# Three token streams instead of two in a coupled feed-forward, with the output gate in the turning matrix

### What is the reference?

```python
gf = global_net(mean over tokens of x)          # one number
out = x
for _ in range(3):
    h = gelu(out @ w1 + b1)
    h = gelu(h @ w2 + b2)
    h = gelu(h @ w3 + b3)
    tf = sigmoid(h @ w4 + b4)
    coupling = 0.1 + adaptive_range * (0.7 * gf + 0.3 * tf - 0.5) * 2.0
    out = out + coupling * twist(out)            # twist: swaps halves, signs
# around it:
x = x + gb * out       # then layer norm, and the attention of layer 2
```

### Which lines change?

The 2048 tokens are three streams, of 768, 768 and 512, each as two parts of 384, 384 and 256 tokens. A stream has two PSUM banks in which all four layers stand in turn: layers 1 and 4 in both, layer 2 in the first, layer 3 in the second. The calls on TensorE, ScalarE and VectorE stand in a new, fully written-out order. The context network's products and the two small products for the values of layer 2 have other banks, and the residual products of chunks 0 and 1 are called in the first and second cycle. `stay_warm(6, 2)` goes. The gate `gb` is no longer multiplied into the state on VectorE (`scale_state`, `last_step`): it stands on the diagonal of the matrix with which the state is turned, and the third cycle has the form of the others. After the feed-forward, the norms and the jobs for queries and keys are called in another order, and the small Exp on `warm` stands behind the first residual norm.

```diff
-        a1 = scores[:, 0, :].rearrange("p (r u t) -> p r u t", r=2, u=2)
-        th = scores[:, 1, :].rearrange("p (r u t) -> p r u t", r=2, u=2)
-        gain = band[:, 2:4, :].rearrange("p b t -> p (b t)").bitcast(F32).rearrange("p (r u t) -> p r u t", r=2, u=2)
-        a2 = sb("a2", [P, 2, C])
-        a3 = sb("a3", [2 * H3, 2, C])
+        a1 = scores[:, 0, :]
+        th = scores[:, 1, :]
+        gain = band[:, 2:4, :].rearrange("p b t -> p (b t)").bitcast(F32)
+        STREAM_START = (0, 768, 1536)
+        STREAM_WIDTH = (384, 384, 256)
+        STREAM_BANK = ((0, 1), (2, 3), (6, 7))
+        STREAMS = len(STREAM_START)
+        a2 = sb("a2", [P, STREAMS, max(STREAM_WIDTH)])
+        a3 = sb("a3", [2 * H3, STREAMS, max(STREAM_WIDTH)])
...
-        CONTEXT_BANK = 7
-        WVP_BANK = 1
+        CONTEXT_BANK = 5
+        WVP_BANK = 4
+        FIRST_LN_BANK = (0, 7, 6, 7)
...
-        def chunk_of(r, u):
-            return 2 * (1 - r) + u
+        def part(r, u):
+            a = STREAM_START[r] + u * STREAM_WIDTH[r]
+            return slice(a, a + STREAM_WIDTH[r])
+
+        def chunks_of(r, u):
+            return range(part(r, u).start // C, (part(r, u).stop - 1) // C + 1)
+
+        def stream_psum(r, u):
+            return bank[STREAM_BANK[r][u]][:, 0:STREAM_WIDTH[r]]
...
-                for r in (1, 0):
+                for r in range(STREAMS):
                     for u in range(2):
                         sp.wait_ge(y_ready[r], (cyc - 1) * 2 + (u + 1))
-                        swap_halves(cyc, chunk_of(r, u))
+                        swap_halves(cyc, part(r, u), swap_ready[r][u])
...
-                nc.scalar.activation(a1[:, r, u, :], bank[2 * r + u], ACT.Gelu, bias=cb1[:, :])\
+                nc.scalar.activation(a1[:, part(r, u)], stream_psum(r, u), ACT.Gelu, bias=cb1[:, :])\
...
+            gelu1(0, 0, 0)
+            gelu1(0, 1, 0)
             gelu1(1, 1, 0)
-            gelu1(0, 0, 0)
+            fetch_side(T + 3)
+            gelu2(0, 0)
             gelu2(1, 0)
-            fetch_side(T + 3)
-            act.wait_ge(gc_psum, 1)
-            nc.scalar.activation(g_a1[:, :], bank[CONTEXT_BANK][0:H2, 0:1], ACT.Gelu, bias=gb1s[:, :], scale=1.0 / S)\
-              .then_inc(gc_ready, 1)
+            context_gelu(0)
+            gelu1(2, 0, 0)
+            gelu3(0, 0)
+            context_gelu(1)
             gelu3(1, 0)
-            act.wait_ge(gc_psum, 2)
-            nc.scalar.activation(g_a2[:, :], bank[CONTEXT_BANK][0:H3, 0:1], ACT.Gelu, bias=gb2s[:, :])\
-              .then_inc(gc_ready, 1)
-            gelu1(0, 1, 0)
-            act.wait_ge(gc_psum, 3)
-            nc.scalar.activation(g_th[:, :], bank[CONTEXT_BANK][:, 0:1], ACT.Tanh, bias=gb3h[:, :], scale=0.5)\
-              .then_inc(gc_ready, 1)
-            tanh_z(1, 0)
-            gelu2(0, 0)
-            gelu3(0, 0)
+            gelu1(2, 1, 0)
+            context_tanh()
+            tanh_z(0, 0, 0)
+            tanh_z(0, 1, 0)
+            gelu2(2, 0)
+            tanh_z(1, 0, 0)
+            gelu3(2, 0)
+            tanh_z(1, 1, 0)
+            gelu1(0, 0, 1)
+            gelu1(0, 1, 1)
+            tanh_z(2, 0, 0)
+            tanh_z(2, 1, 0)
...
+            gelu1(1, 0, 1)
...
+            gelu2(2, 2)
+            gelu3(2, 2)
+            tanh_z(2, 0, 2)
+            tanh_z(2, 1, 2)
...
-            nc.scalar.activation(warm[:, :], ones[:, 0:1], ACT.Exp)
...
             residual_norm(0)
+            nc.scalar.activation(warm[:, :], ones[:, 0:1], ACT.Exp)
+            residual_norm(1)
             first_norm_affine(0)
-            residual_norm(1)
+            first_norm_affine(1)
             fetch_kv(0)
-            first_norm_affine(1)
-            for n in (1, 2):
-                fetch_kv(n)
+            fetch_kv(1)
+            fetch_kv(2)
             first_norm_affine(2)
             first_norm_affine(3)
             fetch_scores(0, 0, 0)
-            for n in (3, 4):
-                fetch_kv(n)
+            fetch_kv(3)
+            fetch_kv(4)
+            fetch_kv(5)
             fetch_scores(0, 0, 1)
-            for n in (5, 6):
-                fetch_kv(n)
+            fetch_kv(6)
...
-                nc.vector.tensor_tensor(last_step[:, :], step_signed[:, :], gb0_col[:, :], ALU.mult)
+                nc.vector.tensor_scalar(gate_diag[:, :], ident[:, :], gb0_col[:, :], None, ALU.mult)
...
+            def state(i, t):
+                return ybuf[:, i % CYCLES, t]
+
+            def couple(r, u, cyc):
+                t = part(r, u)
                 dve.wait_ge(th_ready[r], cyc * 2 + (u + 1))
-                dve.wait_ge(swap_ready[n], 32 * (cyc + 1))
-                return nc.vector.scalar_tensor_tensor(out=gain[:, r, u, :], in0=th[:, r, u, :], scalar=cpl_a[:, :],
-                                                      in1=vT[:, n * C:(n + 1) * C], op0=ALU.add, op1=ALU.mult)
-
-            def state(i, k):
-                return ybuf[:, i, k * C:(k + 1) * C]
-
-            def couple(r, u, cyc):
-                k = chunk_of(r, u)
-                link(coupled(r, u, cyc))
-                nc.vector.scalar_tensor_tensor(out=state(cyc + 1, k), in0=gain[:, r, u, :], scalar=step_signed[:, :],
-                                               in1=state(cyc, k), op0=ALU.mult, op1=ALU.add).then_inc(y_ready[r], 1)
...
-            def scale_state(r):
-                dve.wait_ge(y_ready[r], 2 * (CYCLES - 1))
-                for u in range(2):
-                    n = chunk_of(r, u)
-                    nc.vector.tensor_scalar(state(0, n), state(CYCLES - 1, n), gb0_col[:, :], None, ALU.mult)\
-                      .then_inc(scaled_ready, 1)
...
-            def last_gain(g):
-                r, u = 1 - g // 2, g % 2
-                link(coupled(r, u, CYCLES - 1))
-                dve.wait_ge(scaled_ready, g + 1)
-                nc.vector.scalar_tensor_tensor(out=state(0, g), in0=gain[:, r, u, :], scalar=last_step[:, :],
-                                               in1=state(0, g), op0=ALU.mult, op1=ALU.add).then_inc(gain_ready, 1)
...
-            last_gain(0)
-            last_gain(1)
+            couple(0, 0, 0)
+            couple(0, 1, 0)
+            couple(1, 0, 0)
+            couple(1, 1, 0)
+            couple(2, 0, 0)
+            couple(2, 1, 0)
+            couple(0, 0, 1)
+            couple(0, 1, 1)
+            value_weights()
+            couple(1, 0, 1)
+            couple(1, 1, 1)
+            couple(2, 0, 1)
+            couple(2, 1, 1)
+            couple(0, 0, 2)
+            couple(0, 1, 2)
+            couple(1, 0, 2)
             residual_stats(0)
+            couple(1, 1, 2)
             residual_stats(1)
-            last_gain(2)
-            last_gain(3)
+            couple(2, 0, 2)
+            couple(2, 1, 2)
             residual_stats(2)
             residual_stats(3)
...
             pe.wait_ge(ffn_w_ready, 1)
             def layer1(r, u, cyc):
-                k = chunk_of(r, u)
-                if cyc == 0:
-                    pe.wait_ge(side_ready, FETCHED0 + (k + 1))
+                t = part(r, u)
+                if cyc > 0:
+                    pe.wait_ge(y_ready[r], (cyc - 1) * 2 + (u + 1))
+                elif t.stop > S - P:
+                    pe.wait_ge(side_ready, FETCHED0 + G)
+                elif t.stop > S - C:
+                    pe.wait_ge(early_affine, 1)
                 else:
-                    pe.wait_ge(y_ready[r], (cyc - 1) * 2 + (u + 1))
-                mm(bank[2 * r + u], w1s[:, :],
-                   ybuf[:, bass.ds(cyc, 1), k * C:(k + 1) * C].rearrange("p a t -> p (a t)"),
-                   start=True, stop=True).then_inc(h1_psum[r], 1)
+                    pe.wait_ge(side_ready, FETCHED0 + chunks_of(r, u)[-1] + 1)
+                mm(stream_psum(r, u), w1s[:, :], ybuf[:, cyc, t], start=True, stop=True).then_inc(h1_psum[r], 1)
 
             def layer2(r, cyc):
+                pe.wait_ge(h1_ready[r], cyc * 2 + 2)
                 for u in range(2):
-                    pe.wait_ge(h1_ready[r], cyc * 2 + (u + 1))
-                    last = mm(bank[4 + r][u * H2:(u + 1) * H2, :], w2s[:, :], a1[:, r, u, :], start=True, stop=True)
+                    last = mm(stream_psum(r, 0)[u * H2:(u + 1) * H2, :], w2s[:, :], a1[:, part(r, u)], start=True, stop=True)
                 last.then_inc(h2_psum[r], 1)
 
             def layer3(r, cyc):
                 pe.wait_ge(h2_ready[r], cyc + 1)
-                mm(bank[4 + r][0:2 * H3, :], w3s[:, :], a2[:, r, :], start=True, stop=True).then_inc(h3_psum[r], 1)
+                mm(stream_psum(r, 1)[0:2 * H3, :], w3s[:, :], a2[:, r, 0:STREAM_WIDTH[r]],
+                   start=True, stop=True).then_inc(h3_psum[r], 1)
 
             def layer4(r, cyc):
                 pe.wait_ge(h3_ready[r], cyc + 1)
                 for u in range(2):
-                    mm(bank[(6, 2)[r] + u], w4b[u * H3:(u + 1) * H3, :], a3[u * H3:(u + 1) * H3, r, :],
```

(309 more changed lines are left out.)

### What did one profiled run look like?

How to read it: one execution, slowest core, us unless ns; L and a number is a source line. 1 busy time by engine, 2 the same in 40 slices (tenths; PEclk the granted TensorE clock), 3 DMA queues, 4 the chain that set the end, 5 groups by cost and what they waited for, 6 DMA issues and landing times.

```text
span 358.5 us, 5724 instructions
## 1 busy us (share of the span) xinstructions
PE 341.8 (95%) x2031; PEld 244.0 (68%) x2031; DVE 280.4 (78%) x626; ACT 225.3 (63%) x323; POOL 59.9 (17%) x104
## 2 busy tenths in 40 slices
PE   7989899999999889989989999999999999999996
PEld 7756667877795223653657777777777779866555
DVE  3679988678773437697999999899989998548763
ACT  2344233343235766575898888888888888555462
POOL 3115010001010000260022202322422232001000
PEclk9999999999999999999999999999999999999999
DMA  7500000011100325000000000000000000000102
GB/s 210 131 1 3 2 1 3 0 29 31 31 0 3 87 59 117 0 3 0 0 2 1 2 0 0 0 0 0 0 0 0 0 2 0 2 1 2 29 29 60
DMA packets 11880, 7.53 MB, mean 21 GB/s; under 512 B 4426, under 2 KB 10195, under 8 KB 11859
## 3 DMA queue, kind: packets, MB, share of 16 engines
q1 hardware_dynamic: 11280, 7.25, 7.9%
q10 hardware_dynamic: 578, 0.00, 0.1%
HBM read 3.05 MB, written 1.05 MB: 11 GB/s over the span
## 4 chain that ended last, share of the span: by engine, by line
PE 83%; DVE 8%; ACT 7%; issue 1%; POOL 0%; POOLq 0%
PE b L1633 15%; PE sc L1613 13%; PE turn L1624 7%; PE b L1390 7%; PE sc L1365 6%; PE sc L1454 3%; PE sc L1673 3%; PE turn L1690 2%; PE b L1690 2%; PE sc L1293 2%; PE turn L1377 2%; DVE mx L948 2%; PE b L1377 2%; PE turn L1466 1%; PE turn L1335 1%; PE turn L1461 1%
## 5 line engine op out<-in xcount | busy, mean ns | idle before, releaser
L1633 PE MATMUL b<-v,pT 128*128 128x128 f32 x512 | 62.5, 275 | 0.0
L1633 PEld LDWEIGHTS b<-v,pT 128*128 128x128 f32 x512 | 59.8, 192 | 0.6 <-issue 0.5
L1113 DVE TENSOR_SCALAR band<-scores 128x2048 uint8<-128x2048 f32 (+1 forms) x51 | 56.9, 1171 | 0.9 <-ACT scores L690 0.9
L1613 PE MATMUL sc<-ybuf,qbuf 128*128 128x512 f32 x120 | 54.0, 592 | 0.0
L690 ACT ACTIVATE scores<-sc 128x1024 f32<-128x1024 f32 x32 | 32.7, 1027 | 17.4 <-PE sc L1613 14.5
L1390 PE MATMUL b<-v,pT 128*128 128x128 f32 x272 | 36.4, 280 | 2.0 <-DVE pT L959 2.0
L1390 PEld LDWEIGHTS b<-v,pT 128*128 128x128 f32 x272 | 32.8, 191 | 5.8 <-DVE pT L959 3.7
L1613 PEld LDWEIGHTS sc<-ybuf,qbuf 128*128 128x128 f32 x120 | 21.7, 190 | 22.0 <-issue 22.0
L740 ACT ACTIVATE pT<-turn 128x1024 f32<-128x1024 f32 x32 | 32.8, 1026 | 6.0 <-PE turn L1624 6.0
L1624 PEld LDWEIGHTS turn<-ident,probs 128*128 128x128 f32 x256 | 29.4, 141 | 9.8 <-issue 7.9
L1624 PE MATMUL turn<-ident,probs 128*128 128x128 f32 x256 | 33.3, 273 | 1.4 <-ACT pT L740 1.2
(11 more groups left out here) (276 smaller groups left out, 576.4 us busy)
## 6 DMA issues: line engine op xcount, KB each, us to landing
qT<-ybuf SPq DMA_DIRECT2D x24, 128.0 KB, 2.3
xres<-in_L_attn_x SPq DMA_DIRECT2D x4, 256.0 KB, 4.7
out<-xres SPq DMA_DIRECT2D x4, 256.0 KB, 2.3
wmod<-in_L_wmod SPq DMA_DIRECT2D x2, 192.0 KB, 4.3
wmod<-in_L_wmod SPq DMA_DIRECT2D x1, 384.0 KB, 5.2
wfc_raw<-in_L_ffn_w_fc SPq DMA_DIRECT2D x4, 64.0 KB
wpr_raw<-in_L_ffn_w_proj SPq DMA_DIRECT2D x1, 256.0 KB
wqkv<-in_L_attn_W_qkv SPq DMA_DIRECT2D x1, 192.0 KB, 4.8
```

The costliest lines, as they stand in the source:

```text
L1113: last = nc.vector.tensor_scalar(steps8[:, k, a:b], scores[:, u, a:b], BAND_EDGES[k] / SCALE1, float(BAND_FLIPS[k]), ALU.is_ge, ALU.mult)
L1613: last = mm(bank[c], qbuf[:, u, :], kT[:, c * C:(c + 1) * C], start=True, stop=True)
L1633: last = mm(bank[6 + u][:, 0:P], pT[:, k // TPC, k % TPC, :], v[:, k, :], start=(k == 0), stop=(k == T - 1))
```

### How fast was the old version?

| what | value |
|---|---|
| time, median of 3 runs | 360.84 us (360.18 to 361.53) |
| the profiled execution: its time | 360.72 us |
| the profiled execution: its span | 358.5 us |
| granted TensorE clock over the span | 0.999 |
| TensorE busy | 341.8 us (95%) |
| VectorE busy | 280.4 us (78%) |
| ScalarE busy | 225.3 us (63%) |
| GpSimd busy | 59.9 us (17%) |
| chain that ended last, by engine | PE 83%, DVE 8%, ACT 7% |

### Faster or slower?

Change in run time: -0.52%.

The changed kernel takes 358.96 us (median of 6 runs, 358.73 to 359.58) against 360.85 us (360.18 to 361.9) for the kernel before in the same comparison: 1.89 us less, a ratio of 0.9948 with a 95% interval of 0.993 to 0.9967. The profiled execution took 358.84 us with a span of 357.0 us; its granted TensorE clock was 1.0.

What follows compares the result with a forecast made beforehand. Bound by TensorE when it has work, otherwise by the ScalarE and VectorE round trip. 4.3 us idle plus 0.7 filler make 5.0; about 0.8 stays, so 4.2 us less: 356.6 us, between 353.6 and 360.6.

Steps and rivals of the forecast that it cites:

- idle time and filler: Layer 1's feed-forward and its result's turn, 111.5 to 156.0 us: 4.3 us TensorE idle plus 0.7 filler, at most 5.0 back.
- 0.8 us would stay: In-order queues and the round trip of the last, narrow stream should keep about 0.8 us of the 5.0 us.
- unchanged columns mean unchanged work: TensorE's streamed columns for the network stay as they were, so its work does not shrink, except for 0.71 us of filler.
- a narrow last stream costs little: End of the feed-forward: the last stream's round trip, with in-order queues, keeps only about 0.8 us of the gain.
- what follows moves forward: After 156 us: what follows waits for this stage and should move forward with it.
- The way to the slower side: Feed-forward cycles: hand-set orders misfit latencies, one 2.29 us wait each, 6.9 against 5.0 us gained, 362.7 us; slower 0.11.

### Why the prediction had the direction right and the size wrong

**The main cause.** The kernel became 1.89 us faster because a third stream, with the order of calls that goes with it, gives TensorE something to multiply during the round trips through ScalarE and VectorE. It became only that much faster because the third stream makes TensorE change the shape of its array more often, 43 times instead of 26 in the stretch from the first layer-1 product to the first full score tile. TensorE's waits in that stretch fell from 6.05 to 2.22 us. Putting two streams back, with the rest of the change kept, brought 5.76 us of waits and a time of 360.72 us, level with the kernel before. On the other side, the products of the four layers took 31.98 us instead of 30.04 for the same columns; giving layer 3 the shape of its neighbours, with zeros in the added half, took ten of the changes and 1.20 us of that away and brought the kernel to 357.51 us.

**The waits: the mechanism right, the sum partly by chance.** The forecast was 5.0 us of idle time and filler up to 156.0 us, of which 0.8 us would stay, 4.2 us net. Measured over the longer stretch up to the score tile, 3.83 us of waits and 0.71 us of filler went, 4.54 us. That the two sums agree is luck. Up to 156.0 us only 2.8 us went, since more stayed than foreseen: 0.84 and 1.38 us before the products of the first two norms. Two waits behind 156.0 us, 0.96 and 0.78 us in the kernel before, went too, and the forecast had not counted them.

**TensorE's work: wrong, and this is the step that failed.** The forecast held that unchanged columns mean unchanged work, so that nothing had to be added. The products took 1.94 us more in the layers and 0.57 us more outside them, 2.51 us against the 4.54 us that went; this leaves the 2.03 us by which the stretch became shorter. The column price is seen where products of one shape follow one another: three groups in the chain of the kernel after, with three different weights (1.72 us for two products of 512 columns, 0.86 for one, 3.45 for four) all make 0.86 us for 512:

```profile
164.67 1.72 PE sc L1593 x4
166.38 0.86 PE b L1557 x2
167.24 3.45 PE sc L1677 x8
```

By that price the columns of the network take 25.8 us in three cycles (30 passes of 512 in all: in a cycle four for layer 1, and two for each other layer, where the two halves of a stream stand side by side). The kernel before paid 4.2 us on top and the changed one 6.2 us. The ten changes of shape that the padded layer 3 took away were worth 0.15 us each, with what they cost the products beside the layers; by that, the 17 changes that the third stream added make 2.6 us, an estimate, and 2.51 us were measured. With two streams put back, a like sum gives 0.6 us for four changes where 0.96 us were measured, so a smaller part of the price may have another cause. The four layers need 128\*128, 128\*64 twice and 32\*128 of the array in turn, and a stream goes through all of them in each cycle, however narrow it is. The Trainium skill says of this, in "TensorEngine Tiling (Array Packing)", Key Properties, that "Mode switching requires drain"; the traces agree in that each change costs time, 0.35 us for the two around one layer 3.

**The end of the stage: not foreseen in its form.** The forecast took it that a narrow last stream costs little and that what follows moves forward. It did move, but the first two norms hang on a chain of VectorE statistics, about 2.8 us on GpSimd (148.01 to 150.84 us in the trace after) and ScalarE, which a denser TensorE does not shorten. With the two norms no longer waiting for GpSimd, and the small Exp with its table load moved away from between them, the kernel took 357.26 us, 1.7 us less. The table load is a small part of that: with it alone moved away the second norm started 0.38 us earlier and still waited 1.04 us for GpSimd.

**The way to the slower side: not taken.** The forecast's way to a slower kernel was a new wait of 2.29 us in each cycle, if the hand-set orders did not fit the latencies. They fit: no wait at all is left within the three cycles. The third stream's price came from TensorE's own steps and not from a new wait, and so it stood in no row of idle time.

### What carries over to other kernels?

One more interleaved stream pays when the engine it feeds has waits to fill, but price each change of array shape with it: with a third stream the changes rose from 26 to 43 and the overhead above the pure columns from 4.2 to 6.2 us, and it is read from the steps between starts, since the trace counts it as busy. Where neighbouring products have different shapes, padding the smaller with zeros to the shape of its neighbours can be free in columns, as it was here for layer 3. When an engine becomes dense, look for the next chain that did not get shorter; here it was the statistics of a layer norm through three other engines.

### What did the runs show of the hardware?

Two changes of the array's shape between 128\*64 and 128\*128, around one product, took 0.35 us of TensorE time (0.53 + 0.79 + 0.63 us with them, 0.43 + 0.65 + 0.52 without), and the records show the engine as busy in that time. A 128\*64 product of 512 columns moved on after 0.85 us when the next product had its shape and after 1.01 us when it had not. A change of weights within one shape showed no such price: the groups of 512 columns above follow each other at 0.86 us a product, whichever weights they use.
